# Moving two products of a chunked delta rule to other PSUM banks, each with its own semaphore

### Which function is being tuned?

```python
def step(state, inp):
    q_i, k_i, v_i, g_i, dec_i, kcd_i = inp
    attn = jnp.einsum('bhcd,bhed->bhce', q_i, k_i) * dec_i
    v_new = v_i - jnp.einsum('bhcd,bhde->bhce', kcd_i, state)
    out_i = jnp.einsum('bhcd,bhde->bhce', q_i * jnp.exp(g_i)[..., None], state) + jnp.einsum('bhce,bhed->bhcd', attn, v_new)
    g_last = g_i[..., -1]
    state = state * jnp.exp(g_last)[..., None, None] + jnp.einsum('bhcd,bhce->bhde', k_i * jnp.exp(g_last[..., None] - g_i)[..., None], v_new)
    return (state, out_i)
```

### Which lines change?

The query product goes to columns 0 to 255 of bo, where the attention products come later, and waits for o of the chunk before; it has its own semaphore, on which ScalarE makes t1. The key product signals VectorE alone. The T product waits only for R. The state product goes to columns 256 to 511 of bk and signals VectorE as soon as it is done; the attention products follow it, once t1 is made. The lists of steps are the same.

```diff
@@ TensorE
                     elif kind == "Ba":
                         c = s[1]
                         pe.wait_ge(s_supd, h.B(8, c + 1))
-                        mm(bk[:, 0:256], qk[b][:, 1, c * CH:(c + 1) * CH], S[:], start=True, stop=True)
-                        mm(bk[:, 256:512], qk[b][:, 0, c * CH:(c + 1) * CH], S[:], start=True,
+                        mm(bk[:, 0:256], qk[b][:, 1, c * CH:(c + 1) * CH], S[:], start=True,
                            stop=True).then_inc(s_afull, 1)
+                        pe.wait_ge(s_o, h.B(8, c))
+                        mm(bo[:, 0:256], qk[b][:, 0, c * CH:(c + 1) * CH], S[:], start=True,
+                           stop=True).then_inc(s_qfull, 1)
                     elif kind == "Bb":
                         c = s[1]
                         pe.wait_ge(s_r, h.B(8, c + 1))
-                        pe.wait_ge(s_bkfree, h.B(8, c + 2))
...
                         pe.wait_ge(s_y, h.B(8, c + 1))
-                        if c:
-                            pe.wait_ge(s_o, h.B(8, c))
                         if c < NCH - 1:
-                            mm(bo[:, 256:512], ktok[b][:, c, :], yl[:], start=True, stop=True)
+                            mm(bk[:, 256:512], ktok[b][:, c, :], yl[:], start=True, stop=True).then_inc(s_sfull, 1)
+                        pe.wait_ge(s_t1, h.B(8, c + 1))
                         for r in range(RATIO):
@@ ScalarE
-                        act.wait_ge(s_r, h.B(8, c + 1))
+                        act.wait_ge(s_qfull, h.B(8, c + 1))
                         if c >= 2:
                             act.wait_ge(s_osq, h.B(8, c - 1))
                         for r in range(RATIO):
                             last = nc.scalar.activation(t1[c % 2][:, r * HD:(r + 1) * HD],
-                                                        bk[:, 256 + r * HD:256 + (r + 1) * HD], ACT.Copy,
+                                                        bo[:, r * HD:(r + 1) * HD], ACT.Copy,
                                                         scale=eg[b][:, 2 * c + r:2 * c + r + 1])
-                        last.then_inc(s_bkfree, 1)
+                        last.then_inc(s_t1, 1)
@@ VectorE
                         c = s[1]
-                        dve.wait_ge(s_cfull, h.B(8, c + 1))
                         if c < NCH - 1:
+                            dve.wait_ge(s_sfull, h.B(7, c + 1))
                             for r in range(RATIO):
                                 u = 2 * c + r
                                 last = v.scalar_tensor_tensor(S[:, r * HD:(r + 1) * HD], S[:, r * HD:(r + 1) * HD],
                                                               egl[b][:, u:u + 1],
-                                                              bo[:, 256 + r * HD:256 + (r + 1) * HD],
+                                                              bk[:, 256 + r * HD:256 + (r + 1) * HD],
                                                               ALU.mult, ALU.add)
                             last.then_inc(s_supd, 1)
                         else:
+                            dve.wait_ge(s_qfull, h.B(8, c + 1))
                             v.memset(S[:], 0.0).then_inc(s_supd, 1)
-                        dve.wait_ge(s_bkfree, h.B(8, c + 2))
+                        dve.wait_ge(s_cfull, h.B(8, c + 1))
```

More of the change, by code:

```diff
@@ L488, in build @@
         s_r = sem("r_ready")
-        s_bkfree = sem("qs_scaled")
+        s_qfull = sem("qs_products")
+        s_t1 = sem("qs_scaled")
+        s_sfull = sem("state_products")
         s_bfull = sem("w_products")
@@ L1197, in _ @@
                 v.memset(expo[:], -0.5).then_inc(s_init, 1)
-                v.memset(msq[:], 0.0).then_inc(s_bkfree, 1)
                 dve.wait_ge(s_mask, 32)
```

### What does the profiler show before the change?

The page is one execution under the profiler, slowest core; times in us unless marked ns, Lnnn a source line. Parts: engine busy times, 40 slices in busy tenths (PEclk is TensorE's granted clock), DMA queues, the critical chain, the costliest instruction groups (busy, mean ns, idle before and its releaser), DMA issues. The chain is left out here.

```text
span 3607.4 us, 67592 instructions
## 1 busy us (share of the span) xinstructions
PE 2937.7 (81%) x22030; PEld 2051.7 (57%) x22030; DVE 2372.6 (66%) x5171; ACT 1900.2 (53%) x4529; POOL 1194.7 (33%) x1544
## 2 busy tenths in 40 slices
PE   5578888888887878887887878888888888768999
PEld 4356566656665656566665555665666566644343
DVE  3577777767677767676777777776767677533222
ACT  1366566656665656565665656665666566520010
POOL 0243334333333443344343334433333344300000
PEclk7699999989999999898999989998999899878999
DMA  1211111111111111111111111111111111120000
GB/s 50 66 44 44 44 42 33 43 42 44 40 41 39 44 45 44 45 44 43 33 44 44 44 44 38 36 43 42 44 40 41 39 44 38 20 88 0 6 6 12
DMA packets 461875, 142.28 MB, mean 39 GB/s; under 512 B 360089, under 2 KB 443289, under 8 KB 456628
## 3 DMA queue, kind: packets, MB, share of 16 engines
q1 hardware_dynamic: 461492, 137.43, 15.8%
HBM read 92.54 MB, written 44.83 MB: 38 GB/s over the span
## 5 line engine op out<-in xcount | busy, mean ns | idle before, releaser
L686 PE MATMUL pp<-hT,wq 128*128 128x512 f32 x1024 | 488.2, 616 | 22.9 <-DVE XI L1211 16.0
L1283 POOL TENSOR_SCALAR ff<-oss,rq 128x2 f32<-128x2 f32 x256 | 92.4, 361 | 881.2 <-ACT t L970 869.4
L1261 POOL TENSOR_TENSOR XI<-raw,XI 128x512 f16<-128x512 f32 x192 | 222.0, 1156 | 402.8 <-ACT XI L926 400.7
L783 PE MATMUL bk<-S,qk 128*128 128x256 f32 x512 | 190.1, 455 | 185.0 <-DVE S L1161 127.6
L686 PEld LDWEIGHTS pp<-hT,wq 128*128 128x128 f32 x1024 | 192.7, 198 | 238.0 <-issue 178.3
L1152 DVE SCALAR_TENSOR_TENSOR R<-bk,neg,vs 128x128 f32<-128x128 f32 x512 | 155.7, 346 | 258.0 <-PE bk L784 253.1
L794 PE MATMUL bk<-R,TT 128*128 128x128 f32 x1024 | 205.1, 333 | 103.9 <-ACT t L954 101.1
L815 PE MATMUL pp<-wz,hT 128*128 128x256 f32 x1024 | 273.7, 416 | 0.0
L794 PEld LDWEIGHTS bk<-R,TT 128*128 128x128 f32 x1024 | 170.8, 230 | 179.3 <-DVE R L1152 73.0
L954 ACT ACTIVATE t<-bk,eg 128x128 f32<-128x128 f32 x512 | 159.0, 361 | 214.7 <-DVE R L1152 214.7
L1181 DVE SCALAR_TENSOR_TENSOR on<-o,ff,zs 128x128 f32<-128x128 f32 x512 | 196.1, 429 | 113.1 <-POOL ff L1289 94.1
(11 more groups left out here) (214 smaller groups left out, 6935.5 us busy)
## 6 DMA issues: line engine op xcount, KB each, us to landing
gb<-gate_rows SPq DMA_DIRECT2D x32, 1024.0 KB, 6.1
n_rows<-gb SPq DMA_DIRECT2D x128, 256.0 KB, 2.3
wq<-in_wqkv SPq DMA_DIRECT2D x32, 512.0 KB, 3.2
wz<-in_wz SPq DMA_DIRECT2D x32, 256.0 KB, 3.2
wo<-in_wo SPq DMA_DIRECT2D x32, 256.0 KB, 4.0
block_inverses<-WH SPq DMA_DIRECT2D x64, 128.0 KB, 1.8
NB<-n_rows SPq DMA_DIRECT2D x32, 128.0 KB, 3.0
Tw<-block_inverses SPq DMA_DIRECT2D x256, 16.0 KB, 2.8
```

The source lines that it names most:

```text
L686: last = mm(ps[:], wq[a][:, kt, co:co + HD], hT[:, kt, at:at + BLK], start=(kt == 0), stop=(kt == KT - 1))
L783: mm(bk[:, 0:256], qk[b][:, 1, c * CH:(c + 1) * CH], S[:], start=True, stop=True)
L1261: g_.tensor_tensor(blocks(XI[l - 1], size, 0, 1, 0), XF[g].rearrange("p u (q e) -> p u q e", e=size), blocks(XI[l - 1], size, 0, 0, 0), AL ...
```

### How long did it take before?

| | before |
|---|---|
| time, median of 3 | 3607.14 us (3599.48 to 3612.33) |
| profiled execution | 3609.0 us, span 3607.4 us |
| TensorE matmul busy (PE) | 2937.7 us, 81% |
| VectorE busy (DVE) | 2372.6 us, 66% |
| ScalarE busy (ACT) | 1900.2 us, 53% |
| GpSimd busy (POOL) | 1194.7 us, 33% |
| granted TensorE clock, mean | 0.903 |

### What did the forecast say?

The prediction took one chain through the 256 chunk steps to bound the kernel, with TensorE standing still for it in program order. 85 + 25 - 15 = 95 us of gain gave 3512 us, range 3475 to 3560.

### Faster or slower?

Run time went down by 3.2%.

The changed kernel takes 3493.99 us (median of 4, 3488.48 to 3497.62) against 3606.92 before (median of 4); the ratio is 0.9683, 95% interval 0.9663 to 0.9703. The profiled execution took 3496.72 us.

What follows compares the result with a forecast made beforehand.

Steps and rivals of the forecast that it cites:

- The links: Chunk 6 of a half, key product to T product: R about 0.4 us sooner, T product another 0.65, about 1.05 us together.
- The query product's new wait for o: TensorE, query product waiting for o of the chunk before: should be short, o ending before the key product is through.
- 85 us back of the 101.1 us: TensorE's wait for the scaled query product t, 101.1 us before: 85 us of it gained.
- 25 us back of the 127.6 us: TensorE's wait for the state, 127.6 us before: 25 us gained, as the state update no longer waits for the attention products.
- 15 us given back to other waits: Other waits that grow after the change: 15 us taken off the gain.
- The sum of 95 us: Whole kernel: 85 + 25 - 15 = 95 us gained.

### Why was the prediction right in its direction and wrong in its sum?

The forecast was a gain of 95 us, to 3512; measured were 113 us, from 3606.92 to 3493.99.

The main cause: moving the query product out of the key product's bank takes two links out of the chain of each chunk. R, which VectorE makes from the key product, no longer waits for the query product, and the T product, which TensorE makes from R, no longer waits for t, the query product that ScalarE scales. With that move alone the kernel took 3480.80 us against 3611.63 (ratio 0.9657); the whole change gave 0.9683, and the intervals overlap. The two links weigh the same: with the T product waiting for t again the changed kernel fell back to 0.9848, with R waiting for both products again to 0.9855.

- **The links, forecast as about 1.05 us in a chunk 6, where little other work of TensorE covers them: right.** From key product to T product the traced chunk went from 2.49 to 1.41 us, 1.08 less. The query product's new wait for o cost nothing: no idle time stands before it anywhere in the trace.
- **85 us back of the 101.1 us for which the T product waited: right at its place.** That wait is gone; 9.8 us are left, now for R.
- **25 us back of the 127.6 us for which TensorE waited for the state: wrong in sign.** That wait rose to 150.5 us. The gain was to come from a state update that no longer waits for the attention products; by the trace before, VectorE had waited for TensorE's products ahead of only 59 of the 224 updates. The query product's move by itself, without the early signal, lengthened TensorE's wait for the state just as much, to 154.9 us. With the state product's own bank and signal alone the kernel gained 0.37% (0.9963, interval 0.9947 to 0.9979); beside the query product's move it added nothing measurable.
- **15 us given back to other waits: far too small.** TensorE stood still 669.7 us before (span less busy) and 643.0 after. Of the 91.3 us saved at the T product (101.1 - 9.8), other waits took back all but 26.7: the wait for the state grew by 22.9, a wait for the gate tile gb outside the chain by 16.0 (17.1 to 33.1), the wait for y by 11.6 (38.4 to 50.0), and smaller ones by the rest.
- **Left out of the sum: the granted clock.** TensorE ran the same 22030 matmuls in 85.6 us less, as the mean clock rose from 0.903 to 0.924. That is the larger part of the 112.3 us in the trace. The sum of 95 us thus came near the measured gain by luck, as two errors offset each other: idle time shrank by 26.7 us, not 95, and shorter matmuls, which it did not have, brought the other 85.6.

That gaps of TensorE lower the clock is shown for one place. Four useless products in the gaps of chunk 6 of the kernel before left the links there as long as they were (2.49 us in the traced chunk), kept the clock at its upper level (1.00 instead of 0.64 in the stretch behind; over 31 halves 0.00 us at the lower level instead of 3.87 in each), and made the kernel 1.1% faster (0.9888).

That the shorter links raised the clock of the changed kernel is argued, not shown. Chunk 6 accounts for 75.6 of the 154.5 us by which the time at the lower level shrank over the 31 halves (515.4 to 360.9); in the other chunks nothing was tested. And in chunk 6 itself the clock was at its lower level for 1.43 us of each half in the changed kernel, and for 1.31 us with the state product's move alone, where both links and the gaps were as long as before. Nor do the shares of idle and busy time say what each would have brought alone: in the trace with the state product's move alone TensorE was busy 53.9 us less than before and stood still 25.9 us more.

By the Trainium skill, PSUM — Partial Sum Buffer, section "PSUM bank collisions raise a hardware error", two engines may not be in one bank on the same partitions at once, disjoint columns included. That is why products for two readers in one bank put their readers in a row; no run here shows a collision, as the semaphores of every kernel that was run keep the engines apart.

### What carries over to other kernels?

Where one bank holds two products that different engines read, see whether the reader on the chain waits for the other's product, and the next product for the other reader: a bank and a semaphore for the side product took out both links here. Before counting on an earlier signal, read in the trace what ended the receiver's wait; an engine that is late by itself gains little (0.37% here). And cost a wait of TensorE twice, as idle time, part of which goes to the next wait of the chain, and as the clock that the matmuls behind it may run at.

### What was not expected of the hardware?

Gaps of little more than a microsecond can cost clock. In the traced chunk 6 of the kernel before, TensorE stood still for 1.08 and then 1.36 us, with products between; the clock then fell to its lower level (1.2 of 2.4 GHz), which made a mean of 0.64 over the stretch behind, though TensorE was busy there for 4.76 of 4.76 us. So it went in 27 of 31 halves; in the other four the clock stayed up, in one of them behind gaps of 1.03 and 1.45 us, and no run here shows what makes the difference. By the Trainium skill, TensorE: Matmul & The Clock Gate, section "A second HAM failure mode: psum-queue depth-cycling", frequent short idle times of TensorE between groups of matmuls made the clock of another kernel swing between its two levels; the trace agrees, with the two gaps of 1.08 and 1.36 us ahead of the fall. Work that nobody reads, put into such gaps, made a kernel faster: 3569.15 us against 3611.63.
